# Attention over chunks of edges: the products of slots 6 and 7 move from VectorE to ScalarE, row by row

## What was changed

VectorE multiplies three pairs a chunk, slots 0 to 5. Slots 6 and 7 have a PSUM tile of their own, `wa_ps`, which TensorE fills for the next chunk before it adds to the sums. ScalarE reads it in 32 instructions a chunk, one for each of two slots and 16 rows i, each 32 elements wide, with h as the scale of each partition. The pairs of VectorE alternate between the two buffers of `w_ps` over three pairs, TensorE's second `weigh` of the next chunk stands behind the sums, the tiles `hs` and `ids` have four sets for eight, and ScalarE's loop handles four chunks a pass.

```diff
-        ids = s.sb("ids", [P, SETS, CHUNK + 1], I32)
-        hs = s.sb("hs", [P, SETS, CHUNK, D])
+        ids = s.sb("ids", [P, EA_SETS, CHUNK + 1], I32)
+        hs = s.sb("hs", [P, EA_SETS, CHUNK, D])
...
+        wa_ps = s.ps("wa_ps", [P, 2, 2 * C2])
...
                         for q in range(SETS):
                             pool.wait_ge(ids_ready, settled(pool, reg, zeroed, k + (r * 2 + (q + 1))))
                             pool.indirect_dma_start(ea[:, q % EA_SETS].rearrange("p c k -> p (c k)"), None, g.ea_d,
-                                                    bass.IndirectOffsetOnAxis(ids[:, q, CHUNK:CHUNK + 1], 0)).then_inc(gathered[q % 2], 16)
-                            pool.wait_ge(w_used, settled(pool, reg, zeroed, (k + (q + 1)) * 4))
+                                                    bass.IndirectOffsetOnAxis(ids[:, q % EA_SETS, CHUNK:CHUNK + 1], 0)).then_inc(gathered[q % 2], 16)
+                            pool.wait_ge(w_used, settled(pool, reg, zeroed, (k + (q + 1)) * PAIRS_DVE))
                             for e in range(CHUNK):
-                                pool.indirect_dma_start(hs[:, q, e, :], None, g.h_d[:],
-                                                        bass.IndirectOffsetOnAxis(ids[:, q, e:e + 1], 0)).then_inc(gathered[q % 2], 16)
+                                pool.indirect_dma_start(hs[:, q % EA_SETS, e, :], None, g.h_d[:],
+                                                        bass.IndirectOffsetOnAxis(ids[:, q % EA_SETS, e:e + 1], 0)).then_inc(gathered[q % 2], 16)
                         pool.reg_add(k_reg, k_reg, SETS)
                     pool.wait_ge(counts_ready, settled(pool, reg, zeroed, r + 2))
                     lists.build(pool, builds, counts_of(r + 1), g.flat_d[1])
...
-                def weigh(k, b, pairs):
-                    if pairs[0] == 0:
-                        pe.wait_ge(ea_t_ready, k + 2)
-                    for pair in pairs:
-                        pe.wait_ge(w_used, k * 4 + (pair + (4 * SETS - 1)))
-                        for r in range(2):
-                            mm = pe.matmul(w_ps[:, pair % 2, r, :], ea_t[:, b, 2 * pair + r, :], w6[:], start=True, stop=True)
-                        mm.then_inc(w_done, 1)
+                def weigh_act(k, b):
+
+                    pe.wait_ge(ea_t_ready, k + 2)
+                    pe.wait_ge(wa_used, k + 1)
+                    for r in range(2):
+                        mm = pe.matmul(wa_ps[:, r, :], ea_t[:, b % 2, 2 * PAIRS_DVE + r, :], w6[:], start=True, stop=True)
+                    mm.then_inc(wa_done, 1)
+
+                def weigh(k, b, pair):
+
+                    pe.wait_ge(w_used, k * PAIRS_DVE + (pair + (PAIRS_DVE * EA_SETS - 1)))
+                    for r in range(2):
+                        mm = pe.matmul(w_ps[:, (b + pair) % 2, r, :], ea_t[:, b % 2, 2 * pair + r, :], w6[:], start=True, stop=True)
+                    mm.then_inc(w_done, 1)
...
                     with pe.Fori(0, sets * (SETS // 4) - 1):
                         k = pe.snap(k_reg)
                         for b in range(4):
-                            weigh(k + b, b % 2, (2, 3))
+                            weigh(k + b, b, 2)
+                            weigh_act(k + (b + 1), b + 1)
                             add(k + b, 0)
-                            weigh(k + (b + 1), (b + 1) % 2, (0, 1))
+                            weigh(k + (b + 1), b + 1, 0)
                             add(k + b, 1)
+                            weigh(k + (b + 1), b + 1, 1)
                             turn(k + (b + 2), (b + 2) % 4)
                         pe.reg_add(k_reg, k_reg, 4)
...
-                def copy(k):
+                def next_ids(b, at):
+                    act.activation(ids[:, b % EA_SETS, :], flat[:, bass.ds(at, 1), :].rearrange("p o e -> p (o e)"),
+                                   ACT.Copy).then_inc(ids_ready, 1)
+
+                def copy(k, b):
                     act.wait_ge(turned, k + 1)
-                    act.wait_ge(w_done, k * 4 + 4)
-                    act.activation(ea_t[:, bass.ds(k % 2, 1)].rearrange("p o c e -> p (o c e)"),
+                    act.wait_ge(w_done, k * PAIRS_DVE + PAIRS_DVE)
+                    act.activation(ea_t[:, b % 2].rearrange("p c e -> p (c e)"),
                                    t_ps[:].rearrange("p c e -> p (c e)"), ACT.Copy).then_inc(ea_t_ready, 1)
 
-                def mask(k, at):
+                def mask(k, b, at):
 
                     act.wait_ge(gathered[0], ((k + 2) // 2) * (16 * CHUNK + 16))
                     act.wait_ge(gathered[1], ((k + 1) // 2) * (16 * CHUNK + 16) + 16)
-                    act.activation(ea[:, bass.ds(k % EA_SETS, 1), :, EA_ONES + 3].rearrange("p o c -> p (o c)"),
-                                   ids[:, bass.ds(k % SETS, 1), 0:CHUNK].rearrange("p o e -> p (o e)"),
+                    act.activation(ea[:, b % EA_SETS, :, EA_ONES + 3],
+                                   ids[:, b % EA_SETS, 0:CHUNK],
                                    ACT.Relu, bias=last_row[:, 0:1]).then_inc(masked, 1)
-                    next_ids(k + 2, at + 2)
-
-                def exps(k):
+                    next_ids(b + 2, at + 2)
+
+                def weigh_rows(k, b):
+
+                    act.wait_ge(wa_done, k + 1)
+                    act.wait_ge(sums_done, k + 1)
+                    for r in range(2):
+                        for i in range(D):
+                            mul = act.activation(e12[:, b % 4, 2 * PAIRS_DVE + r, i].rearrange("p a j -> p (a j)"),
+                                                 wa_ps[:, r, i * 2 * D:(i + 1) * 2 * D], ACT.Copy,
+                                                 scale=hs[:, b % EA_SETS, 2 * PAIRS_DVE + r, i:i + 1])
+                    mul.then_inc(wa_used, 1)
+
+                def exps(k, b):
                     act.wait_ge(subbed, k + 1)
-                    for a, b in ((0, HALF), (HALF, CHUNK + 1)):
-                        act.activation(e2_rows(k, a, b), e2_rows(k, a, b), ACT.Exp).then_inc(exped, 1)
+                    for first, last in ((0, HALF), (HALF, CHUNK + 1)):
+                        rows = e12[:, b % 4, first:last].rearrange("p r i a j -> p (r i) a j")[:, :, 1, :]
+                        act.activation(rows, rows, ACT.Exp).then_inc(exped, 1)
 
                 act.wait_ge(zeroed, 6)
                 act.activation(warm[:], zeros[:, 0:1], ACT.Exp)
...
+                    with act.Fori(0, sets * (SETS // 4) - 1):
+                        k, at = act.snap(k_reg), act.snap(at_reg)
+                        for b in range(4):
+                            copy(k + (b + 1), b + 1)
+                            weigh_rows(k + (b + 1), b + 1)
+                            mask(k + (b + 3), b + 3, at + (b + 3))
+                            exps(k + b, b)
+                        act.reg_add(k_reg, k_reg, 4)
+                        act.reg_add(at_reg, at_reg, 4)
...
                 def step(c, k, swap):
 
                     def pair(p):
-                        dve.wait_ge(w_done, k * 4 + (p + 9))
+                        dve.wait_ge(w_done, k * PAIRS_DVE + (p + (2 * PAIRS_DVE + 1)))
                         dve.tensor_tensor(slots(k, 2 * p, 2 * p + 2).rearrange("p r i a j -> p r i (a j)"),
-                                          w_ps[:, p % 2].rearrange("p r (i c) -> p r i c", i=D),
-                                          hs[:, bass.ds(k % SETS, 1), 2 * p:2 * p + 2, :].rearrange("p o r i -> p (o r) i")
+                                          w_ps[:, bass.ds((k + p) % 2, 1)].rearrange("p o r (i c) -> p (o r) i c", i=D),
+                                          hs[:, bass.ds(k % EA_SETS, 1), 2 * p:2 * p + 2, :].rearrange("p o r i -> p (o r) i")
                                           .unsqueeze(3).broadcast_to([P, 2, D, 2 * D]), ALU.mult).then_inc(w_used, 1)
 
                     pair(0)
...
                     products(k, 0)
                     rescale(k)
                     pair(2)
-                    pair(3)
                     products(k, 1)
                     if swap is not None:
                         swap()
-                    dve.wait_ge(w_used, k * 4 + (4 * SETS + 4))
+                    dve.wait_ge(w_used, k * PAIRS_DVE + (PAIRS_DVE * EA_SETS + PAIRS_DVE))
+                    dve.wait_ge(wa_used, k + 2)
                     grid = best[:].rearrange("p r (i j) -> p r i j", i=D)
                     c.step(dve.tensor_tensor(grid, e2(k, 0, HALF), e2(k, HALF, CHUNK), ALU.max))
                     c.step(dve.tensor_tensor(best[:, 0:2], best[:, 0:2], best[:, 2:4], ALU.max))
...
-EA_SETS = 4
+EA_SETS, PAIRS_DVE = 4, 3

```

More of the change, by code:

```diff
@@ L1618, in stage_attention @@
             s.sem, ("subbed", "exped", "num_ready", "scaled", "sums_done", "stored", "sums_zero"))
+        wa_done, wa_used = s.sem("wa_done"), s.sem("wa_used")
         gathered = [s.sem(f"gathered{b}") for b in range(2)]
@@ L1747, in _ @@
                     turn(k + 1, 1)
```

(45 more changed lines are left out.)

## What the kernel has to compute

```python
w_m = (efeat @ W_msg + b_msg).reshape(E, in_f, -1)
w_a = (efeat @ W_attn + b_attn).reshape(E, in_f, -1)
h_src = feat[src][:, :, None]
e1 = w_m * h_src
e2 = w_a * h_src
seg_max = jax.ops.segment_max(e2, dst, num_segments=N)
ex = jnp.exp(e2 - seg_max[dst])
denom = jax.ops.segment_sum(ex, dst, num_segments=N)
attn = ex / denom[dst]
ft = jax.ops.segment_sum(e1 * attn, dst, num_segments=N)
return ft.sum(axis=1)
```

## Baseline

| | |
|---|---|
| time, median of 3 | 3915.52 us (3910.88 to 3916.6) |
| profiled execution: its time, and the span in the trace | 3919.98 us, 3918.3 us |
| busy over the span: PE, DVE, ACT, POOL | 70%, 70%, 26%, 64% |
| mean granted clock of TensorE | 0.865 |
| L1796 exponentials, ScalarE | 224 instructions, 1155 ns each |
| L1781 copy of the turned attributes, ScalarE, from 2200 to 3850 us | 112 instructions, 1009 ns each |
| L1730 matmuls of the sums | 1808 records, 686 ns each |
| GpSimd busy from 2600 to 3000 us | 322.77 us, 254 instructions |
| L1788, the mask of two neighbouring chunks | starts at 3204.36 and at 3217.39 us |

### One profiled run, no edit

One profiled execution on the slowest core, in us unless ns is written; L12 is line 12 of the kernel. 1 busy time (PEld: TensorE's weight loads), 2 busy tenths in 40 slices (PEclk: granted clock), 3 DMA queues, 4 the chain that ended last, 5 costly groups with the idle time before them and its releaser, 6 DMA issues. The chain is left out here.

```text
span 3918.3 us, 58493 instructions
## 1 busy us (share of the span) xinstructions
PE 2727.3 (70%) x16334; PEld 1504.8 (38%) x16392; DVE 2745.0 (70%) x4558; ACT 1017.3 (26%) x1877; POOL 2510.4 (64%) x2433
## 2 busy tenths in 40 slices
PE   0008687925988888888884477777777777777773
PEld 0007577813554555454542133323333333333331
DVE  6529633214666666666664699999999999999994
ACT  3405444102332223222221122222222222222220
POOL 4040144437777777777774788888888877777752
PEclk9999977757999999999997688888888888888887
DMA  7100010036666666666662110011111001010110
GB/s 265 31 9 0 17 44 8 8 31 147 169 173 167 171 173 168 167 171 169 166 175 61 29 15 16 16 16 16 16 16 16 16 15 16 15 16 15 16 21 2
DMA packets 154106, 272.55 MB, mean 70 GB/s; under 512 B 82849, under 2 KB 101778, under 8 KB 152483
## 3 DMA queue, kind: packets, MB, share of 16 engines
q0 software_dynamic: 98784, 237.54, 25.3%
q1 hardware_dynamic: 53579, 18.26, 2.1%
q10 hardware_dynamic: 1688, 16.01, 1.0%
HBM read 245.69 MB, written 26.75 MB: 70 GB/s over the span
## 5 line engine op out<-in xcount | busy, mean ns | idle before, releaser
L1686 POOL DMA_INDIRECT att_hs<-h_table,att_ids x896 | 1139.0, 1271 | 273.0 <-issue 267.9
L1323 POOL DMA_INDIRECT shf_rows<-sheaf_table,shf_ids x896 | 890.6, 994 | 299.5 <-issue 290.7
L1730 PE MATMUL att_sum_ps<-att_e,all_const 128*128 x1808 | 968.3, 686 | 131.3 <-DVE att_sum_ps L1866 131.3
L1373 PE MATMUL shf_sum_ps<-shf_rows,shf_spread_msg 128*128 x1792 | 712.3, 532 | 2.8 <-DVE shf_spread_msg L1524 2.8
L1730 PEld LDWEIGHTS att_sum_ps<-att_e,all_const 128*128 128x128 f32 x1808 | 388.7, 221 | 630.9 <-issue 614.8
L1884 DVE TENSOR_TENSOR att_e<-att_w_ps,att_hs 128x1024 f32 x448 | 526.2, 1217 | 37.4 <-issue 37.4
L1796 ACT ACTIVATE att_e<-att_e x224 | 248.2, 1155 | 985.1 <-DVE att_e L1906 985.1
L1722 PE MATMUL att_w_ps<-att_w,att_ea_t 128*128 128x512 bf16 x839 | 256.9, 411 | 278.0 <-DVE att_e L1884 272.7
L1373 PEld LDWEIGHTS shf_sum_ps<-shf_rows,shf_spread_msg 128*128 128x128 f32 x1792 | 328.7, 199 | 219.8 <-issue 64.2
L1906 DVE TENSOR_TENSOR att_e<-att_e x112 | 286.5, 2558 | 3.9
L1503 DVE TENSOR_TENSOR shf_prod<-shf_v_sb,shf_own 128x256 f32 x112 | 47.7, 426 | 340.8 <-ACT shf_squares L1461 339.4
(11 more groups left out here) (348 smaller groups left out, 3484.4 us busy)
## 6 DMA issues: line engine op xcount, KB each, us to landing
ea_parts<-early_ea_parts ACTq DMA_DIRECT2D x11, 1420.0 KB
shf_rows<-sheaf_table,shf_ids POOLq DMA_INDIRECT x896
att_hs<-h_table,att_ids POOLq DMA_INDIRECT x896, 2.4
early_ea<-in_edge_attr SPq DMA_DIRECT2D x11, 568.0 KB, 10.5
sheaf_table<-n_hot SPq DMA_DIRECT2D x25, 204.0 KB, 1.9
chunk_lists<-off_no_lists SPq DMA_DIRECT2D x2, 972.0 KB
shf_flat<-chunk_lists POOLq DMA_DIRECT2D x2, 972.0 KB, 5.7
att_flat<-chunk_lists POOLq DMA_DIRECT2D x2, 972.0 KB, 5.5
```

The lines of the kernel that those rows point to most:

```text
L1323: pool.indirect_dma_start(rows[:, q, e, :], None, g.table_d[:], bass.IndirectOffsetOnAxis(ids[:, q, e:e + 1], 0)).then_inc(gathered[q % 2] ...
L1373: mm = pe.matmul(sum_ps[:, 0:C_NODE - C_IOTA], spread_msg[:, b, t].rearrange("p l d -> p (l d)"), rows[:, bass.ds(k % SETS, 1), t, 2 * D + ...
L1686: pool.indirect_dma_start(hs[:, q, e, :], None, g.h_d[:], bass.IndirectOffsetOnAxis(ids[:, q, e:e + 1], 0)).then_inc(gathered[q % 2], 16)
L1730: mm = pe.matmul(sum_ps[:], g.const[:, C_EYE:C_EYE + P], slots(k + 3, r, r + 1).rearrange("p r i a j -> p (r i a j)"), start=False, stop=F ...
```

## Measured

About level: a run takes 0.46% less time than it did.

The changed kernel takes 3898.31 us (median of 6 runs, 3887.98 to 3906.49) against 3915.52 us for the kernel before; the ratio is 0.9954, 95% interval 0.994 to 0.9968. It is faster by 17 us, where 38 us were forecast. The row of busy times on its page (span 3895.6 us) follows.

What follows compares the result with a forecast made beforehand. VectorE sets the pace, but nearly full GpSimd lets through at most 15 + 34 = 49 us of its 136 us saving; less 10 us for fewer h slots, about 38 us, gives 3878 us, 8 times in 10 between 3835 and 3930 us.

Steps and rivals of the forecast that it cites:

- That GpSimd lets only a part of VectorE's saving through: Gathers, 14.1 us a chunk on GpSimd, let through at most 49 us (15 + 34) of VectorE's 136 us.
- That TensorE does not matter: No term for TensorE's order in the sum; only some 1 us a chunk of ScalarE waiting for TensorE.
- That ScalarE keeps up: 32 small ScalarE instructions at 0.21 us take 6.7 us; ScalarE's 11.5 us a chunk stays under GpSimd's 14.1 us.
- The rival: Each scaled ScalarE instruction costs its whole 0.32 us, 15.0 us a chunk, kernel about 4000 us; any slower outcome had 0.17.
- The smaller sets of h: Slots of h shrink from eight to four, so GpSimd runs less far ahead; 10 us taken off the gain.

Runs made afterwards that it cites:

- VectorE's saving alone: The kernel before with VectorE's fourth pair cut from 16 rows to one, no other engine's work or order changed: 3879.54 us, ratio 0.993.

## Afterwards

### Why the prediction was right in its direction and wrong in its size

**The main cause of the outcome.** The move of the products saved VectorE 122 us of work and the kernel became 17 us faster, because two other limits lay just beneath. The change itself raised one of them: it put TensorE's second weight multiplication of the next chunk behind the second half of the sums, and closed a loop of 13.2 us (rescale, first half of the sums, weigh, second half, weigh, VectorE's second pair, products, rescale). VectorE, which could run a chunk in 11.9 us, waited 94.6 us in it. The loop is that long only where TensorE runs the first half of the sums, at least in part, at the lower of its two clock levels: 65 of 86 chunks without a change of tile were such and took 13.1 to 14.4 us, and the other 21 took 11.9 us. The other limit is GpSimd, whose nine gathers take 14.3 us a chunk on average. With the weigh put back in front the kernel took 3876.9 us, with six gathers of h for eight (slots 6 and 7 take zeros) 3884.6 us, and with both 3805.8 us, where the changed kernel takes 3892.9 us: 87 us together on one chip, and about 16 and 8 us alone, measured on another chip on which the kernel before takes the same time. The 8 us lie within the intervals; the 87 us do not. With both edits the 45 chunks whose first half ran at the lower clock took 11.9 to 12.2 us, so without the late multiplication and the full GpSimd the clock costs next to nothing here.

**That GpSimd lets only a part of VectorE's saving through: right.** The prediction added 8 gathers of 1.58 us and one of 1.5 us to 14.1 us a chunk, and took at most 49 of 136 us from it (111 x 1.22 is 135 us, a slip that changes nothing). VectorE's fourth pair cut to one row, with nothing else of the kernel before changed, gave 3879.5 us against 3909.4 us: 30 us of the 112 us that VectorE saved. They came where the prediction put them: by the 55th of the 112 chunks, near 3000 us, the kernel was 2.6 us ahead, and behind it the tiles of four chunks took 58.0 us for 59.7 us. The way it holds VectorE was not named in the prediction. ScalarE's mask waits for the gathers, and the exponentials stand behind the mask: VectorE waited 79.1 us for exponentials in that run.

**That TensorE does not matter: the step that failed.** The prediction's sum had terms for VectorE, GpSimd and ScalarE and none for TensorE's order; it gave TensorE some 1 us of waiting on ScalarE's side. The diff showed one of the two multiplications for the next chunk moved behind the second half of the sums. In a chunk of the trace of the kernel before the two halves of the sums take 5.39 and 3.60 us and such a multiplication 0.43 us; with VectorE's pair, products and rescaling the loop would have come to 5.39 + 3.60 + 2 x 0.43 + 1.22 + 1.22 + 0.69 = 13.0 us, above the 11.8 us that VectorE was to need. Where both halves take 3.60 us, the same sum gives 11.2 us and the loop holds nothing. The rows of that chunk of the kernel before:

```profile
3205.45 5.39 PE L1730 MATMUL att_sum_ps<-att_e,all_const 128*128 x8 [1.38 <-DVE att_sum_ps L1866]
...
3210.68 1.03 PE L1722 MATMUL att_w_ps<-att_w,att_ea_t 128*128 128x512 bf16 x4
...
3211.54 3.60 PE L1730 MATMUL att_sum_ps<-att_e,all_const 128*128 x8
```

Both multiplications for the next chunk (four matmuls) stand between the halves there, and the second half starts 0.86 us after them. Made in the kernel before, with all pairs left on VectorE, that one move cost 51 us (3960.4 against 3909.4 us), all of it in the 50 chunks whose first half was slow, 1.03 us each. In the changed kernel, undoing it brought 3876.9 us, 32.5 us below the kernel before on that chip, where 38 us were forecast. So about 16 us of the 21 us of gain that were missing are this term.

**That ScalarE keeps up: right.** Forecast were 6.7 us a chunk for the 32 instructions; they take 5.80 us, 0.181 us each, although each record lasts 402 ns, and in the changed kernel VectorE waited only 4.5 us for ScalarE between 2200 and 3850 us. The rival, that each costs its record's length (0.32 us by the mask's record, 402 ns as it came), would have made 32 x 0.402 = 12.9 us and fell. The Trainium skill, on the page "VectorE: DVE Perf Modes", section "The TRN2 errata", gives 172 + N cycles at 1.2 GHz for ScalarE from PSUM to SBUF; for N = 32 that gives an estimate of 0.17 us, near the measured distance and far from the records' length.

**The smaller sets of h: not settled.** The prediction took off 10 us because GpSimd can run less far ahead with four sets. In the trace of the changed kernel GpSimd waited 23.8 us for VectorE's pairs, a wait that the kernel before does not have. Eight sets in the changed kernel were not tried, so what this wait costs stays open. No run shows a cost: VectorE's saving alone, with eight sets, was worth 30 us, and the changed kernel with the late multiplication undone, with four sets, 32.5 us. That 49 - 10 us comes near these is in part luck.

**The range** of 3835 to 3930 us held the time; the gain of 17 us is less than half of the 38 us forecast, for the loop that the sum had at nothing.

### What to carry to other kernels

When work leaves the engine that sets the pace, write down for every other engine the loop that it closes through the semaphores, with the durations of the rows, and do this again for the new order of each queue: a weight multiplication moved behind 3.4 us of sums cost 51 us in one kernel and 16 us in the other. Add the loop up with the matmul durations at each of the two clock levels that the trace shows, as this one held VectorE at one of them and not at the other. Where two limits are about equal, removing each alone shows next to nothing (some 16 and 8 us here) and both together 87 us, so a limit can only be ruled out with the other one gone. And a wait in an in-order queue holds what stands behind it: the mask's wait for a gather delays exponentials that do not need that gather.

### What the runs showed of the hardware

Small ScalarE instructions overlap more than their records suggest: 32 of 402 ns each ran in 5.80 us, one every 181 ns. The mask and the ids that follow them show it too, 0.57 and 0.45 us long and 0.19 us apart at 3205.97 and 3206.16 us.

A gather issued by GpSimd during VectorE's long subtraction (L1942, 3206.02 to 3208.58) took 2.85 us, and ended 0.81 us after it; gathers beside the pairs, which read PSUM, took 0.94 us. The whole attention of the changed kernel shows the same: the 108 gathers that started during such a subtraction took 2.82 to 2.87 us, and 201 of the 211 that started during the products, which have both inputs in SBUF too, took over 1.0 us and ended 0.80 to 0.83 us after them, while the 135 that started during a pair took 0.94 or 0.95 us. This is part of why nine gathers need 14.3 us and not 9 x (0.94 + 0.30) = 11.2 us, so GpSimd's time a chunk hangs in part on what VectorE does, as far as the trace tells. The Trainium skill, "SBUF — State Buffer", section "SBUF: two separate sides", says that a VectorE instruction with two SBUF inputs and a GpSimd instruction that reads SBUF lock a shared pair of ports, the first to start for its whole instruction, and that "the other fully blocks". The trace agrees with a block in these places, and no run here took the subtraction away to measure it.

TensorE's sums ran at the lower clock level (0.50) at the start of the first half in the chunk shown and took 5.27 us for eight matmul records, and 3.60 us at 1.00. In the loop this is 1.7 us of the 13.2 us, more than the 1.3 us by which the loop exceeds VectorE's 11.9 us. A pause of TensorE in front of the sums did not settle the level: the chunk before also had one, of 1.08 us, and started at 1.00. The page "TensorE: Matmul & The Clock Gate" of the Trainium skill, section "What's actually happening", describes two levels, 1.2 and 2.4 GHz, set by how busy the array has been, and the trace shows these two: 0.50 in the window at the start of this chunk's sums, 1.00 in the chunk before and in the second half.
